# A stage's front with four row buffers, and gated inner states moved to GpSimd

## The edit

In stage a the normalised rows go round four buffers, two of them in `hidden`, which the shared expert writes only later (a wait for the last stores of those two is added before its first write). The first group of rows is loaded ahead of the constants. In both mixtures the experts' loads add to one semaphore, and TensorE waits once for all. In stage b, for the fronts of chunks 2 to 7, the product `z` = sigmoid x in moves from VectorE to GpSimd; ScalarE first copies the in product from PSUM into `inner` in SBUF, and TensorE's next in product waits for that copy and not for `z`.

```diff
         xnb = sb("xnb", [P, 2, SG, D])
+        ROWS = 4
         stats = sb("stats", [P, 2, SG, 6])
...
         hidden = sb("hidden", [P, HC, SG * P])
+        halves = hidden[:, :, :].rearrange("p k n -> p (k n)").rearrange("p (q t d) -> p q t d", q=2, t=SG)
+        rows = [xnb[:, 0, :, :], xnb[:, 1, :, :], halves[:, 0, :, :], halves[:, 1, :, :]]
         ys2 = sb("ys2", [P, 2, 2, D])
...
         pV = pb("pV")
-        s_w = [sem(f"w{e}") for e in range(E + 1)]
+        s_shared = sem("shared")
+        s_experts = sem("experts")
         s_filled = sem("filled")
...
         s_L = sem("L")
-        s_kept = [sem(f"kept{q}") for q in range(2)]
+        s_kept = [sem(f"kept{q}") for q in range(ROWS)]
         s_zeros = sem("zeros")
...
             if first == 0:
-                for to, from_ in fixed["loads"]:
-                    sp.dma_start(to, from_).then_inc(s_fixed, 16)
                 for g in range(SGROUPS):
+                    if g == 1:
+                        for to, from_ in fixed["loads"]:
+                            sp.dma_start(to, from_).then_inc(s_fixed, 16)
                     sp.dma_start(x_all[:, g * SG:(g + 1) * SG, :], src_g[g]).then_inc(s_xin[g], 16)
-                sp.dma_start(W[:, SHARED_AT, :], weights[SHARED]).then_inc(s_w[SHARED], 16)
+                sp.dma_start(W[:, SHARED_AT, :], weights[SHARED]).then_inc(s_shared, 16)
                 sp.wait_ge(s_fixed, FIXED)
...
                 sp.wait_ge(s_norm, SG * (i + 1))
-                sp.dma_start(normed_g[first + i], xnb[:, i % 2, :, :]).then_inc(s_kept[i % 2], 16)
+                sp.dma_start(normed_g[first + i], rows[i % ROWS]).then_inc(s_kept[i % ROWS], 16)
             def load_expert(e):
-                sp.dma_start(W[:, plan.experts + e, :], weights[e]).then_inc(s_w[e], 16)
+                sp.dma_start(W[:, plan.experts + e, :], weights[e]).then_inc(s_experts, 16)
             for i in range(2 * plan.groups):
...
             pool.wait_ge(s_ids, 1)
-            for q in range(2):
-                wait(pool, s_kept[q], 16 * ((GROUPS + 1 - q) // 2))
+            for q in range(ROWS):
+                wait(pool, s_kept[q], 16 * ((GROUPS + ROWS - 1 - q) // ROWS))
             for i in range(SLOT_TILES + LAG):
...
                     for t in range(SG):
-                        last = nc.tensor.transpose(turn_bank(i, c)[:, t * P:(t + 1) * P], xnb[:, i % 2, t, c * P:(c + 1) * P], ident)
+                        last = nc.tensor.transpose(turn_bank(i, c)[:, t * P:(t + 1) * P], rows[i % ROWS][:, t, c * P:(c + 1) * P], ident)
                     last.then_inc(s_tr, 1)
...
             if first == 0:
-                pe.wait_ge(s_w[SHARED], 16)
+                pe.wait_ge(s_shared, 16)
             def shared_down(g):
...
             shared_down(plan.groups - 1)
-            for e in range(E):
-                pe.wait_ge(s_w[e], 16)
+            pe.wait_ge(s_experts, 16 * E)
             pe.wait_ge(s_map, 1)
...
                 wait(dve, S["y"], g * 2)
+                if not alone and isinstance(g, int) and (g, b) == (0, 0):
+                    for q in range(2, ROWS):
+                        dve.wait_ge(s_kept[q], 16 * ((GROUPS + ROWS - 1 - q) // ROWS))
                 nc.vector.tensor_tensor(hidden[:, b, :], sg[:, :], gate_up(b)[1][:, :], ALU.mult).then_inc(S["h"], 1)
...
                 dve.wait_ge(s_rs, i + 1)
-                wait(dve, s_tr, DC * (i - 1))
-                wait(dve, s_kept[i % 2], 16 * (i // 2))
+                wait(dve, s_tr, DC * (i - ROWS + 1))
+                wait(dve, s_kept[i % ROWS], 16 * (i // ROWS))
                 for t in range(SG):
-                    nc.vector.tensor_scalar(xnb[:, i % 2, t, :], x_all[:, (first + i) * SG + t, :], mv[:, i % 2, t, 0:1], rstd[:, i % 2, t:t + 1],
+                    nc.vector.tensor_scalar(rows[i % ROWS][:, t, :], x_all[:, (first + i) * SG + t, :], mv[:, i % 2, t, 0:1], rstd[:, i % 2, t:t + 1],
                                             ALU.subtract, ALU.mult).then_inc(s_norm, 1)
...
     "gate_exp": (19, 23, 27, 31), "gate_ln": (19, 23, 27, 31), "gate_sigmoid": (20, 24, 28, 32),
-    "z": (21, 25, 29, 33), "residual": 25, "B": (33, 34), "B_copy": 37, "C": 39, "C_copy": 41,
+    "in_copy": (20, 24, 28, 32), "z": (21, 25, 29, 33), "residual": 25, "B": (33, 34), "B_copy": 37, "C": 39, "C_copy": 41,
     "dt": (36, 38, 41, 43, 45, 47, 49, 51), "dt_exp": (41, 46, 50, 54), "dt_log": (42, 47, 51, 55),
...
         late_x = sb("late_x", [P, CT, D])
+        inner = late_x[:, 2:4, :].rearrange("p t d -> p (t d)")
+        def z_by_pool(c):
+            return not isinstance(c, int) or c > 1
         up = late_x[:, 0:2, :].rearrange("p t d -> p (t d)")
...
         s_z = sem("z")
+        s_in = sem("in")
         s_C = sem("C")
...
             def front(u, c, q):
+                for b in range(EB):
+                    if z_by_pool(c) and u == AT["z"][b]:
+                        n = c * EB + b
+                        pool.wait_ge(s_sigF, 2 * (n + 1))
+                        pool.wait_ge(s_in, n - 2 * EB + 1)
+                        g.tensor_tensor(z[:, q, b, :], eF[:, :], inner, ALU.mult).then_inc(s_z, 1)
                 if u == AT["pow"]:
...
                     n = c * EB + b
+                    if z_by_pool(c) and u == AT["in_copy"][b]:
+                        act.wait_ge(s_fullF[0], c * F_USES[0] + 2 + b)
+                        act.wait_ge(s_z, n)
+                        if isinstance(c, int) and c == 2 and b == 0:
+                            act.wait_ge(s_lout, 32)
+                        a.activation(inner, pF[0][:, :], ACT.Copy).then_inc(s_in, 1)
                     if u == AT["gate_exp"][b]:
...
                             pe.wait_ge(s_hT, DC * (c + 1))
-                            wait(pe, (s_z, s_eF)[bank], c * EB + b - (1 if alone and b else 0))
+                            if bank == 0 and z_by_pool(c) and b > 0:
+                                pe.wait_ge(s_in, c * EB + b - 2 * EB)
+                            else:
+                                wait(pe, (s_z, s_eF)[bank], c * EB + b - (1 if alone and b else 0))
                             for d in range(DC):
...
                 for b in range(EB):
-                    if u == AT["z"][b]:
+                    if u == AT["z"][b] and not z_by_pool(c):
                         dve.wait_ge(s_sigF, 2 * (c * EB + b + 1))
...
```

## The program it belongs to

```python
x = x + 0.5 * moe(layernorm(x))      # shared expert + top 2 of 8 experts
x = x + attn(layernorm(x))
x = x + 0.5 * moe(layernorm(x))

def attn(x):                         # inner width 512, 16 states
    h = rmsnorm(x, norm1_w)
    z = (h @ in_proj.T) * sigmoid(h @ gate_proj.T)
    dt = softplus(z @ dt_w.T + dt_b)
    B, C = split(z @ x_proj.T)       # 16 each
    state[l] = exp(dt[l] * A) * state[l-1] + (dt * z)[l] * B[l]
    x = x + (sum_n(state * C) + z * Dp) @ out_proj.T
    hn = rmsnorm(x, ffn_norm_w)
    return x + (silu(hn @ gate.T) * (hn @ up.T)) @ down.T
```

## Where the time went without the edit

| What | Value |
|---|---|
| Time, median of 3 runs | 2401.59 us (2401.1 to 2404.23) |
| Time of the profiled execution | 2401.99 us |
| Span of the profile | 2400.2 us |
| TensorE busy | 2202.1 us, 92% |
| VectorE busy | 1390.3 us, 58% |
| GpSimd busy | 1370.6 us, 57% |
| ScalarE busy | 989.6 us, 41% |
| Mean granted TensorE clock | 0.969 of full speed |

### Profiler output for the unedited kernel

How to read it: one execution, slowest core, us unless ns; L and a number is a source line. 1 busy time by engine, 2 the same in 40 slices (tenths; PEclk the granted TensorE clock), 3 DMA queues, 4 the chain that set the end, 5 groups by cost and what they waited for, 6 DMA issues and landing times. The chain is left out here.

```text
span 2400.2 us, 31862 instructions
## 1 busy us (share of the span) xinstructions
PE 2202.1 (92%) x8668; PEld 1336.0 (56%) x8669; DVE 1390.3 (58%) x2040; ACT 989.6 (41%) x1821; POOL 1370.6 (57%) x1153
## 2 busy tenths in 40 slices
PE   6999999999878798989899898987899999999998
PEld 3555666666345556555555656464645556666665
DVE  5312222222389999999999999999733112222222
ACT  3102111221566675767577776755331111122221
POOL 1644444443167888797979798887302704444443
PEclk9999999999979899999999999998999999999999
DMA  6243222222221111111111111121303322222222
GB/s 223 102 147 82 45 45 44 45 44 38 76 57 41 53 32 61 33 52 43 49 41 41 54 32 54 44 68 31 119 33 105 106 89 44 44 46 44 44 44 37
DMA packets 95371, 145.87 MB, mean 61 GB/s; under 512 B 13808, under 2 KB 70832, under 8 KB 92816
## 3 DMA queue, kind: packets, MB, share of 16 engines
q1 hardware_dynamic: 63824, 106.91, 13.7%
q0 software_dynamic: 31424, 37.53, 9.7%
HBM read 103.23 MB, written 41.17 MB: 60 GB/s over the span
## 5 line engine op out<-in xcount | busy, mean ns | idle before, releaser
L1183 POOL TENSOR_TENSOR W<-W,b_Bn 128x512 f32<-128x512 f32 x512 | 649.2, 1275 | 184.2 <-DVE x_all L1750 179.4
L1750 DVE TENSOR_TENSOR_SCAN x_all<-b_dA,b_state,W 128x512 f32<-128x512 f32 x512 | 648.2, 1270 | 18.5 <-ACT b_dA L1347 13.4
L1347 ACT ACTIVATE b_dA<-W,b_negA 128x512 f32<-128x512 f32 x512 | 351.6, 687 | 275.1 <-DVE x_all L1750 269.7
L1429 PE MATMUL b_pH<-const,x_all 128*128 128x128 f32 x2048 | 331.8, 289 | 143.9 <-DVE W L1760 117.0
L1429 PEld LDWEIGHTS b_pH<-const,x_all 128*128 128x128 f32 x2048 | 250.3, 147 | 327.0 <-issue 140.9
L1760 DVE SCALAR_TENSOR_TENSOR W<-b_pH,b_C,W 128x512 f32<-128x512 f32 x480 | 348.5, 726 | 10.3 <-PE b_pH L1429 9.2
L334 POOL DMA_INDIRECT x<-a_ys,a_slot_ids x71 | 112.5, 1584 | 154.0 <-DVE a_ys L728 140.0
L334 POOL DMA_INDIRECT out<-c_ys,c_slot_ids x71 | 112.3, 1582 | 153.6 <-DVE c_ys L728 142.0
L696 DVE TENSOR_TENSOR c_hs<-c_sg,c_pU 128x512 f32<-128x512 f32 x71 | 48.9, 688 | 238.7 <-PE c_pU L480 238.7
L696 DVE TENSOR_TENSOR a_hs<-a_sg,a_pU 128x512 f32<-128x512 f32 x71 | 48.9, 688 | 236.5 <-PE a_pU L480 236.5
L326 POOL DMA_INDIRECT c_xs<-normed_c,c_slot_ids x71 | 69.4, 977 | 135.5 <-PE c_pX L471 134.4
(11 more groups left out here) (349 smaller groups left out, 3610.5 us busy)
## 6 DMA issues: line engine op xcount, KB each, us to landing
b_Bn<-b_rows SPq DMA_DIRECT2D x128, 256.0 KB, 3.3
W<-moe SPq DMA_DIRECT2D x18, 1536.0 KB, 7.5
W<-x SPq DMA_DIRECT2D x16, 512.0 KB, 4.3
x_all<-x SPq DMA_DIRECT2D x15, 512.0 KB, 8.7
normed_a<-a_xnb SPq DMA_DIRECT2D x8, 512.0 KB, 3.2
out<-c_ys SPq DMA_DIRECT2D x16, 256.0 KB, 2.1
x<-W SPq DMA_DIRECT2D x7, 512.0 KB, 3.2
normed_c<-W SPq DMA_DIRECT2D x7, 512.0 KB, 2.9
```

The lines of the kernel that those rows point to most:

```text
L1183: g.tensor_tensor(dB[:, u % B_BUFS, :], dtz[:, q, k, :], Bn[:, n % 2, :], ALU.mult).then_inc(s_dB, 1)
L1347: a.activation(dA[u % A_BANKS][:, :], dt[:, q, k, :], ACT.Exp, scale=negA[:, k * N + n:k * N + n + 1]).then_inc(s_dA, 1)
L1429: last = t_.transpose(bank[:, i * P:(i + 1) * P], part, ident)
L1750: v_.tensor_tensor_scan(h[:, n % H_BUFS, k, :], dA[u % A_BANKS][:, :], dB[:, u % B_BUFS, :], initial=state[:, n, k:k + 1], op0=ALU.mult, o ...
```

## Measured

Faster: a run takes 0.6% less time than it did.

| | before | after |
|---|---|---|
| Median | 2401.59 us | 2387.02 us (2386.09 to 2388.65) |
| Span of the profile | 2400.2 us | 2384.3 us |
| Router logits of stage a complete | 50.61 us | 42.86 us |
| First scan of stage b | 652.37 us | 643.31 us |
| Last scan of stage b | 1701.80 us | 1684.74 us |

The ratio to the kernel before is 0.994, with a 95% interval of 0.9928 to 0.9953. Of the 15.9 us by which the span is shorter, 9.1 us had come by the first scan and 8.0 us came between first and last scan (1049.4 to 1041.4 us); what follows the last scan gave 1.1 us back.

The account below looks back on a forecast made before the run. The prediction took TensorE to carry stage a's front and VectorE to be stage b's chain, with savings adding: 2401.6 - 5.5 - 10.4 - 0.3 = 2385.4 us. It predicted 2385 us, range 2377 to 2394 us.

Parts of the forecast that it names:

- The front: Stage a before the shared expert: TensorE's 4.45 us wait goes and rows load about 1.2 us sooner, about 5.5 us saved.
- The mechanism: Stage a's third group of rows: with four buffers it doesn't wait for a store, saving TensorE's 4.45 us, not VectorE's 6.45.
- let the rest of the front only shift: Stage a behind the third group: everything after, routing and shared expert included, moves earlier with it, by about 5.5 us.
- The single semaphore: Experts' loads in both mixtures: one TensorE wait in place of eight gives a few tenths, 0.3 us in the sum.
- The scan stage: Stage b: 14.4 us off VectorE by moving gating products, less 4 us for TensorE's waits, leaves 10.4 us saved.
- The gross term: Stage b, VectorE as the chain: six chunks of four gating products moved, 24 x 0.60 = 14.4 us saved.
- GpSimd would absorb its products: Stage b: GpSimd takes 1.28 us per product, about 31 us, against 120.2 us standing; working three slots ahead absorbs late slots.
- ScalarE's copies meet slack: Stage b: ScalarE's added copies of the in product fall into idle time; no cost was put on them.
- The 4 us taken off for TensorE's thin slack: Stage b: TensorE's 81.7 us slack is unevenly spread, so waits for turned states give back 4 us of the gain.

## Review

### Why the prediction came true, and where its steps missed

The forecast was 2385 us, from 5.5 us saved in the first stage's front, 10.4 us in the scan stage and 0.3 us by the single semaphore. The kernel took 2387.02 us. The sum came out by luck: the front brought more than was forecast and the scan stage less, and the two errors offset each other.

**The front, forecast 5.5 us, measured 9.1 us up to the first scan.** The mechanism was right: VectorE's 6.45 us wait for a store of normalised rows shrank to 0.86 us, and TensorE's third group started 5.49 us earlier, which is what was forecast. The step that failed is the one that let the rest of the front only shift. Before the change, the granted clock was 0.50 (1.2 GHz) for 6.8 us, the end of TensorE's 4.45 us of standing and the 5.4 us behind it, and four router matmuls there took 3.58 us; with four buffers the clock was at 1.00 (2.4 GHz) from the third group on and they took 1.88 us. That is 2.26 us more. With two buffers put back alone, TensorE stood 5.14 us, the clock was at half for 6.7 us and the logits were complete 7.2 us later. The Trainium skill, in "TensorE: Matmul & The Clock Gate", section "What's actually happening", says that a gate lets through a share of the clock's pulses, set by how busy TensorE has been of late. The traces agree as far as they go: behind the first two groups of the front, the clock was at half in the two kernels with the 4.45 and 5.14 us waits, and not in the one without. Another 1.3 us came at the border of the first and second stage. There the engine starts again after 6.3 to 6.4 us without matmuls, at half clock in both kernels (granted clock 0.50 from 604.8 to 611.6 us before and from 594.6 to 601.4 us after). Its first two products before

```profile
605.94 3.75 PE L1569 MATMUL b_pK<-x_all,W 128*128 128x512 f32 x4 [6.43 <-PEq L121]
...
609.49 2.95 PE L1577 MATMUL b_pK<-x_all,W 128*128 128x512 f32 x4
```

and after

```profile
598.04 3.62 PE L1597 MATMUL b_pK<-x_all,W 128*128 128x512 f32 x4 [6.26 <-PEq L121]
...
601.49 1.88 PE L1605 MATMUL b_pK<-x_all,W 128*128 128x512 f32 x4
```

show that full speed came earlier in the second one. No design of the change did this, and it doesn't hold: from TensorE's first product there to the first scan it took 46.4 us before and 45.3 us in the changed kernel, but 45.5 to 46.6 us in five kernels that vary the change. The four of these that keep the four row buffers had their first scan 7.2 to 8.1 us earlier than the kernel before, not 9.1 us. So 7 to 8 us of the front belong to the change, and the rest is luck of this build.

**The single semaphore, forecast a few tenths, measured nothing.** TensorE's first shared matmul was 7.75 us earlier and VectorE's products of the routed tiles behind the wait were 7.74 us earlier; in the last stage too both sides of the wait had moved by the same 17.1 us. The 0.3 us was in the sum without a row for it, and no run changed this semaphore alone.

**The scan stage, forecast 10.4 us, measured 8.0 us.** The gross term was right: 0.60 us of VectorE per gating product, 24 of them, 14.4 us; a chunk of 512 positions is worked in 64 slots, and those numbered 21 and 25, which held a product, lost 0.59 us each. That GpSimd would absorb its products of 1.27 us was right: with the products left out altogether, copies kept, the scan stretch took 1042.0 us against 1041.4 us. The step that failed is "ScalarE's copies meet slack", which put them at nothing and gave no row for it. ScalarE is busy for 41% of the kernel before, but that is a mean, and the slots differ. Each copy takes 0.59 us, and in two of the four places it falls between other work that fills the slot: behind the first of these the decay for a scan came 0.31 us late, behind the other the sigmoid for a feed-forward product 0.32 us, in a third place 0.08 us. TensorE never stood for a copy. Without the copies the kernel took 2382.19 us and the scan stretch 1036.7 us, 4.7 us less; in the six chunks with moved products it was (2.03 - 1.19) x 6 = 5.0 us. So the copy is the main reason why the scan stage gained less than 14.4 us. The 4 us taken off for TensorE's thin slack was less than the whole loss and stood at the wrong engine for most of it: what remained after the copies were gone was (4 x 0.59 - 2.03) x 6 = 2.0 us. That these 2.0 us are TensorE's is shown only in part. One part of it, 0.25 us in slot 43, went away when half a dt product was left out on TensorE, but the chunk as a whole got no shorter. Where the rest of these 2 us would go if TensorE were faster everywhere wasn't tried.

The Trainium skill, in "PSUM — Partial Sum Buffer", section "The four PSUM rules", says that GpSimd cannot touch PSUM. No run here tries it, but it is the reason for the copy: VectorE had read the in product straight from PSUM, and GpSimd reads ScalarE's copy of it in SBUF.

**Not in the forecast:** 0.9 us of the scan stretch's 8.0 came in the first chunk, where nothing had been moved. It isn't a gain to count on: with the copies left out, and the same work in that chunk, it was 0.2 us longer than in the kernel before. What follows the last scan lost 1.1 us.

**The main cause of the measured 14.6 us** is twofold, and each half was taken back alone: four row buffers took away the wait for a store in the first stage's front together with the low clock around it, and the gating products left VectorE, which sets the pace of the scan stage. With the gating product back on VectorE the kernel took 2394.2 us, with 2401.95 us for the kernel before beside it and 2387.02 us for the changed one. So the front's part is about 7.8 us, the scan stage's about 7.2 us. From the other side, with two row buffers put back alone one execution took 2395.69 us, so that four buffers are worth about 8.7 us. Each figure carries an uncertainty of about 1 us, as the next section but one shows.

### What to carry to other kernels

A wait on the engine that carries a stretch can cost more than its own length: look at the granted clock around it, and price the work that follows at both levels. Check the clock that a row gives against the duration of a matmul of known form in it. When work moves off the bounding engine, the helper step it needs elsewhere (here a 0.59 us copy out of PSUM) must be checked in the slots where it lands, and not against a mean busy share: in a few tight slots it took back 4.7 of 14.4 us.

### What the runs showed that was not expected

Every pass of two routed tiles is 0.04 us longer in some builds than in others, though TensorE does the same work in it. In the changed kernel this hit the last stage: its part behind the scatters, before and after, as windows,

```profile
1921.00:2400.20 479.20, 467.40 (x1716) 285.98 (x1714) 116.27 (x227) 88.98 (x149) 183.03 (x145) 0.99 0.27 49
```

```profile
1904.00:2384.30 480.30, 468.62 (x1715) 285.87 (x1714) 116.29 (x227) 88.98 (x149) 182.88 (x145) 0.99 0.27 49
```

is 1.1 us longer. From the first to the last of the 71 tiles, by VectorE's products, the last stage took 412.8 us before and 414.1 us in the changed kernel, and 414.1 to 414.3 us in all five kernels that vary it. So the longer pass of the last stage came with something that all six share and the kernel before lacks; which part of the change that is, no run separates. The first stage's loop took 412.3 us before, in the changed kernel and with the copies alone left out, but 413.7 us with the gating product back on VectorE and in the other three, though no edit touches that loop. The cause stays open in both. At this size, differences of 1 us between kernels aren't to be explained by the edit without looking where in the trace they arise.

The time from scan to scan repeats to within 0.01 us in some 50 of 64 slots, over six chunks and between kernels, so that a loss of 0.1 us per chunk can be placed in its slot although the median of the whole kernel moves by more than that from run to run.
